# Splitting the block one-hots of a router between two engines, and moving a transpose inside a mixture block

### What is the reference?

```python
rh = silu(h @ router_w1.T)
probs = softmax(rh @ router_w2.T)            # 8 experts
rw, sel = top_k(probs, 2)
rw = rw / sum(rw)
# each expert: z, x = split(h @ in_w.T); x = causal_conv4(x) + cb
#              out = (silu(x) * silu(z)) @ out_w.T          (inner width 512)
# result = sum over the two picked experts of rw * out;  x = x + result
```

### Which lines change?

GpSimd builds only the block one-hots of the odd rows of a chunk; VectorE builds those of the even rows, each just before the slot one-hot of its row. In the mixture `turn(b + 1)` moves from the head of a block to behind `act_turn(b - 1)`, between the two halves of the convolution; `high(b + 1)` and `low(b + 1)` move behind the split of the block before's activation on ScalarE and VectorE.

```diff
@@ GpSimd, routing
-                    for k in range(CHUNK):
+                    for k in range(1, CHUNK, 2):
                         r = c * CHUNK + k
                         ins = pool.tensor_scalar(on_blk[:, c % 2, k], cols[:, 0:BLK_COLS], blk[:, r:r + 1], rows[:, r:r + 1],
                                                  ALU.is_equal, ALU.mult)
@@ VectorE, routing
                     for k in range(CHUNK):
                         r = c * CHUNK + k
+                        if k % 2 == 0:
+                            dve.tensor_scalar(on_blk[:, c % 2, k], cols[:, 0:BLK_COLS], blk[:, r:r + 1], rows[:, r:r + 1],
+                                              ALU.is_equal, ALU.mult)
                         ins = dve.tensor_scalar(on_slot[:, c % 2, k], cols[:], slot[:, r:r + 1], None, ALU.is_equal)
                     ins.then_inc(slots_made, 1)
@@ TensorE, mixture
                     before, live = base, b < NBLK
-                    if b + 1 < NBLK:
-                        turn(b + 1)
                     if live:
 ...
                         conv_in(b, base, 0)
                     if b:
                         act_turn(b - 1)
+                    if b + 1 < NBLK:
+                        turn(b + 1)
                     if live:
                         conv_in(b, base, 1)
                     if b:
@@ ScalarE, mixture
                     if b > 1:
                         evacuate(b - 2)
-                    if b + 1 < NBLK:
-                        high(b + 1)
                     if b < NBLK:
 ...
                         act.activation(a_hi[:], ps_a[:], ACT.Copy).then_inc(a_high, 1)
+                    if b + 1 < NBLK:
+                        high(b + 1)
@@ VectorE, mixture
-                    if b + 1 < NBLK:
-                        low(b + 1)
                     if b:
 ...
                         dve.tensor_tensor(a_lo[:], ps_a[:], a_hi[:].bitcast(F32), ALU.subtract).then_inc(a_low, 1)
+                    if b + 1 < NBLK:
+                        low(b + 1)
```

### What did one profiled run look like?

How to read it: one execution, slowest core, us unless ns; L and a number is a source line. 1 busy time by engine, 2 the same in 40 slices (tenths; PEclk the granted TensorE clock), 3 DMA queues, 4 the chain that set the end, 5 groups by cost and what they waited for, 6 DMA issues and landing times. The chain is left out here.

```text
span 2104.8 us, 37364 instructions
## 1 busy us (share of the span) xinstructions
PE 1827.7 (87%) x11313; PEld 1116.9 (53%) x11313; DVE 1180.5 (56%) x1522; ACT 965.9 (46%) x1862; POOL 1067.2 (51%) x1632
## 2 busy tenths in 40 slices
PE   6858999879997899999998572699999999999965
PEld 5723333333332333333332552588888888888855
DVE  6658777667875778778783645233333333333325
ACT  4514665546665566665666530233333333333324
POOL 5524434343242533535435637566666666666625
PEclk9968999989998999999999765799999999999987
DMA  4495264452635526365322730225335563544323
GB/s 160 136 155 126 83 112 154 100 139 84 116 127 112 140 81 121 119 114 152 118 96 70 289 123 1 63 64 179 84 69 195 189 195 68 191 122 140 69 65 115
DMA packets 115235, 254.47 MB, mean 121 GB/s; under 512 B 16142, under 2 KB 63956, under 8 KB 110932
## 3 DMA queue, kind: packets, MB, share of 16 engines
q1 hardware_dynamic: 88924, 205.50, 35.0%
q0 software_dynamic: 26128, 46.59, 9.7%
HBM read 167.06 MB, written 84.97 MB: 120 GB/s over the span
## 5 line engine op out<-in xcount | busy, mean ns | idle before, releaser
L818 ACT ACTIVATE at_probs<-at_ps_s 128x512 f32<-128x512 f32 (+3 forms) x1280 | 597.8, 535 | 426.8 <-PE at_ps_s L767 222.4
L842 DVE TENSOR_REDUCE at_mx<-at_ps_m 128x2 f32<-128x1024 f32 (+3 forms) x640 | 658.1, 1061 | 199.2 <-PE at_ps_m L720 102.6
L720 PE MATMUL at_ps_m<-at_k,at_q 96*128 96x512 bf16 (+3 forms) x1280 | 369.7, 362 | 61.8 <-issue 20.6
L764 PE MATMUL at_ps_s<-at_q,at_k 108*128 108x512 bf16 (+3 forms) x1280 | 372.2, 358 | 35.8 <-issue 13.8
L1464 PE MATMUL mx_ps_x<-w_buf,mx_h_hi 128*128 x1136 | 363.0, 401 | 0.0
L1423 POOL DMA_INDIRECT mx_got<-xn_d,rows_g x284 | 272.3, 959 | 94.7 <-issue 86.2
L782 PE MATMUL at_ps_o<-at_probs,at_v 128*32 128x512 f32 (+3 forms) x2560 | 303.2, 546 | 5.0 <-ACT at_o_t L826 3.9
L764 PEld LDWEIGHTS at_ps_s<-at_q,at_k 108*128 108x128 bf16 x1280 | 108.6, 98 | 363.0 <-ACT at_probs L818 251.1
L1464 PEld LDWEIGHTS mx_ps_x<-w_buf,mx_h_hi 128*128 128x128 f32 x1136 | 208.3, 188 | 44.5
L1464 PE MATMUL mx_ps_x<-w_buf,mx_h_lo 128*128 x568 | 224.8, 396 | 0.0
L668 POOL TENSOR_TENSOR at_nm<-at_nm,at_zero 128x16 bf16<-128x16 f32 x32 | 7.1, 221 | 397.0 <-DVE at_nm L848 397.0
(11 more groups left out here) (202 smaller groups left out, 2794.4 us busy)
## 6 DMA issues: line engine op xcount, KB each, us to landing
wexp<-ex_out SPq DMA_DIRECT2D x96, 512.0 KB, 2.9
w_buf<-wexp SPq DMA_DIRECT2D x32, 1536.0 KB, 14.6
ex_raw<-win_t SPq DMA_DIRECT2D x80, 256.0 KB, 4.6
ex_taps<-taps_t SPq DMA_DIRECT2D x64, 256.0 KB, 4.3
qk_parts<-pj_part SPq DMA_DIRECT2D x32, 384.0 KB, 2.7
at_q<-qk_parts SPq DMA_DIRECT2D x48, 256.0 KB, 8.9
at_k<-qk_parts SPq DMA_DIRECT2D x48, 256.0 KB, 18.4
mx_got<-xn_d,rows_g POOLq DMA_INDIRECT x284, 2.8
```

What stands on the lines that cost most here:

```text
L720: ins = pe.matmul(ps_m[:, slot, i, 0:width], qb[b][0:QK_ROWS, h, rows:rows + P], kb[b][0:QK_ROWS, h, ch * 512:ch * 512 + width], start=Tru ...
L764: ins = pe.matmul(ps_s[:, s % S_BANKS, 0:width], kb[b][0:S_ROWS, h, u * P:(u + 1) * P], qb[b][0:S_ROWS, h, q0:q0 + width], start=True, sto ...
L818: act.activation(probs[:, unit % 2, h, 0:width], ps_s[:, s % S_BANKS, 0:width], ACT.Exp, scale=SCORE_SCALE).then_inc(exped, 1)
L842: dve.tensor_reduce(mx[:, q % 2, qt, 2 * pair:2 * pair + 2, ch], ps_m[:, slot, :, 0:width], AX.X, ALU.max).then_inc(slot_read, 1)
```

### How fast was the old version?

| what | value |
|---|---|
| median of three runs | 2102.65 us (2101.76 to 2106.93) |
| the profiled execution: its own time, its span | 2106.66 us, 2104.8 us |
| whole span: TensorE, VectorE, ScalarE, GpSimd busy | 87%, 56%, 46%, 51% |
| 1277 to 1320 us (block list): TensorE, VectorE, GpSimd busy | 15.14, 15.55, 39.24 of 43 us; granted TensorE clock 0.50 |
| 1480 to 1560 us (mixture): TensorE, VectorE, ScalarE, GpSimd busy | 80.00, 27.09, 26.45, 53.10 of 80 us; granted clock 1.00 |

### What happened to the run time?

Run time went down by 1.3%.

The kernel takes 2075.23 us (2073.71 to 2078.89) against 2102.48, medians of four runs each: a ratio of 0.9869 (0.985 to 0.9888), and by that ratio 27.5 us less (23.5 to 31.5). It is faster, as forecast, but by more: 2082 was the forecast and 2077 the lower end of its range.

The account below looks back on a forecast made before the run. GpSimd's one-hots were taken to pace the block list, and TensorE to be busy without a gap in the mixture. 18.5 us from the list plus 2 from the first block made 20.5 us less: 2082 us, range 2077 to 2090.

Parts of the forecast that it names:

- The list: While the block list is built: the slower of GpSimd and VectorE sets 19.6 to 21.5 us for 39.24; 18.5 us less.
- VectorE and GpSimd slowing each other: In the block list, both engines busy throughout: a third more per operation, 7 us less gain, time 2089 us.
- The mixture: TensorE busy without a gap, so moving the transposes neither removes nor adds work; only the opening block gains, 2 us.
- Without a gap: In the mixture: TensorE is always busy, so the transposes' new place in its order changes no work there.
- The other half of the step: In the mixture: next block's rows ready about 2.4 us after the transposes, some 4 us of work behind them: no wait.
- The first block: At the mixture's start: TensorE's idle 1.9 us, waiting for the second block's gather ahead of the gate, goes; 2 us.

### Why was the prediction right in kind and too small?

The forecast was 2082 us, 20.5 us less, of which 18.5 in the list of blocks and 2 in the mixture. The kernel takes 2075.2 us, 27.5 us less (23.5 to 31.5). The main cause is the shorter list, 19.0 us by the traces (41.41 us to 22.45); the mixture gave 6.1 us (702.06 to 695.92), three times what was forecast, and that term is the one that failed. With it corrected the sum is 25.1 us and the time 2077.5 us, just inside the range that began at 2077; the last 2.4 us, which put the time outside, are found in no stage that the change touches.

**The list: right.** The step was that GpSimd sets the pace with 0.613 us per one-hot, that half of them on VectorE leaves each engine 2.45 to 2.69 us per chunk of eight rows, and that nothing else runs there, so the end moves by the same amount. It came to 2.50 us per chunk and 19.0 us in all, for 18.5 forecast. With this part of the change alone the list also took 22.5 us, the mixture stayed at 702.6, and the kernel was 22 us faster (17 to 28). One step inside it was wrong and did not matter: a block one-hot of 72 columns was priced at no more than a slot one-hot of 128 (0.224 us, 1.79 for eight). It costs 0.234 us from start to start, the slot one-hot 0.196; that the slot one-hot was priced too high made up for it.

**VectorE and GpSimd slowing each other: hardly.** The forecast named it as a loss of 7 us. A one-hot of GpSimd lasted 0.64 us in place of 0.60. From start to start, before, it took 0.58 us while VectorE stood still and 0.62 to 0.78 beside VectorE's one-hots, so the forecast's mean of 0.613 held part of the loss already. In the change it takes 0.625 us, just what VectorE needs for its three operations per pair of rows (0.234 + 2 x 0.196): the two run in step, and why is not shown. With all one-hots on VectorE and GpSimd idle, VectorE's operations cost the same to 0.01 us, and the list took 29.3 us, so GpSimd's half is worth about 7 us.

**The mixture: the step that failed.** The forecast said that TensorE works there without a gap, so that moving the transposes neither adds nor removes anything but one wait in the first block, and that GpSimd's gathers would start later within a block. "Without a gap" was read from one stretch of 80 us in which TensorE was busy for 80.00; other stretches of the same kernel, in the same view, show less. The columns are the stretch, its length, and the busy us of each engine (with the number of instructions), then granted TensorE clock, DMA share and GB/s:

```profile
1400.00:1480.00 80.00, 79.83 (x444) 67.88 (x444) 26.40 (x32) 25.85 (x40) 52.57 (x50) 1.00 0.50 150
1480.00:1560.00 80.00, 80.00 (x446) 68.29 (x445) 27.09 (x33) 26.45 (x41) 53.10 (x52) 1.00 0.32 70
1560.00:1640.00 80.00, 79.57 (x447) 67.98 (x446) 27.09 (x33) 26.17 (x41) 52.12 (x49) 1.00 0.50 151
...
1800.00:1880.00 80.00, 79.15 (x440) 67.21 (x439) 26.40 (x32) 25.85 (x40) 52.20 (x49) 1.00 0.50 150
```

The three with a gap have a DMA share of 0.50, the one without 0.32: in the former an expert's weights come in. Six blocks out of 71 were 0.4 to 1.3 us too long, 4.3 us in all, because a gather that lands after 2.7 us in a quiet stretch took 10.4 (medians) beside the weights, and up to 12.0. The Trainium skill, page "DMA: Bandwidth & Descriptors", section "Issuing engines are not separate DMA queues", says that transfers started by different engines run on the same 16 DMA engines and interleave; the trace agrees, for GpSimd's gathers and SyncE's weights, with those 2.7 and 10.4 us.

The lead of the gathers, from the issue of a block's last one to the transposes that read it, did not shrink, as the forecast's wording suggests, but grew. GpSimd's timeline of one block, before and then after:

```profile
1504.59 0.94 POOL L1428 DMA_INDIRECT mx_w_slot<-w_d,rows_w  x1 [1.76 <-ACT mx_y L1538]
1505.84 1.61 POOL L1435 DMA_INDIRECT res_d<-mx_y,rows_s  x1 [0.30 <-issue]
1507.76 0.99 POOL L1423 DMA_INDIRECT mx_got<-xn_d,rows_g  x1 [0.30 <-issue]
...
1511.56 0.95 POOL L1423 DMA_INDIRECT mx_got<-xn_d,rows_g  x1 [0.30 <-issue]
1514.28 0.94 POOL L1428 DMA_INDIRECT mx_w_slot<-w_d,rows_w  x1 [1.77 <-ACT mx_y L1538]
```

```profile
1512.38 0.99 POOL L1426 DMA_INDIRECT mx_got<-xn_d,rows_g  x1 [1.75 <-PE mx_ps_h L1460]
...
1516.18 0.94 POOL L1426 DMA_INDIRECT mx_got<-xn_d,rows_g  x1 [0.30 <-issue]
1517.43 0.94 POOL L1431 DMA_INDIRECT mx_w_slot<-w_d,rows_w  x1 [0.30 <-issue]
```

Before, the transposes that freed the buffer began at 1503.65, but GpSimd stood in line with its weight slot, which waits for ScalarE's output, and then scattered an output; the last of the four gathers went out at 1511.56, and the transposes that read it were due two blocks of 9.69 us after 1503.65, at 1523.03: 11.5 us, less than the slowest gather's 12.0. After, those two are done by the time the transposes (1511.07) free the buffer, the gathers follow at once, the last at 1516.18, due at 1511.07 + 2 x 9.675 = 1530.42: 14.2 us, more than the slowest gather of before. With the old place of the transposes and one more gather buffer, a block more of lead, the long blocks vanished as well: that shows the late gathers as their cause. (Every block took 0.06 us more there, for a reason that is open, so that kernel came to 2104.3 us.) That the 2.8 us of lead are what cured it in the change follows from these rows and from the end of the waits, and fits the size; it was not varied by itself. The transposes also no longer stand right ahead of the gate, where most of the lost time lay, and no run separates the two. With the mixture's part of the change alone the kernel was 6.9 us faster (3.8 to 9.9).

The other half of the step held, namely that the next block's rows would be split in time with the transposes in their new place. The forecast estimated some 4 us of TensorE's work behind a block's transposes; it is 4.25 us in the change (1511.86 to 1516.11), VectorE's low part ends 1.7 us before that, and no wait for it shows behind the first block.

**The first block: right in kind, its size within what the traces scatter.** The forecast gave it 2 us, the idle time in which TensorE waited for the second gather ahead of the gate. In these two traces it gave 0.8: from the first transposes to the end of the first block's convolution 15.79 us before (1332.39 to 1348.18), 14.98 after (1307.61 to 1322.59). The idle 4.25 us did become 2.58, but TensorE then ran longer at the lower of its two clocks. The same view as above, at the head of the mixture, before and after:

```profile
1338.50:1341.50 3.00, 2.90 (x10) 2.40 (x11) 0.00 (x0) 0.90 (x1) 2.39 (x3) 0.50 0.27 74
1341.50:1348.00 6.50, 6.50 (x29) 5.22 (x28) 1.23 (x1) 2.01 (x3) 4.98 (x6) 0.98 0.30 88
```

```profile
1312.00:1317.00 5.00, 4.84 (x11) 3.80 (x12) 0.00 (x0) 0.60 (x1) 3.78 (x5) 0.50 0.29 80
1317.00:1322.50 5.50, 5.50 (x28) 4.42 (x26) 1.23 (x1) 1.03 (x1) 3.83 (x5) 0.95 0.27 74
```

Some 3 us of work went by at a granted clock of 0.50 (1.2 GHz) before, some 5 us after. The forecast took the idle time as gain and left the clock out. But the clock does not rise at the same point in every run: the same stretch took 15.79, 16.04 and 17.12 us in the three traces with the transposes in the old place, and 14.54, 14.79 and 14.98 in the three with the new, so the gain lies between 0.8 and 2.6 us, 1.5 in the mean, and the forecast's 2 is not refuted.

**The rest.** The blocks that were never long went from 9.69 to 9.67 us, about 1 us over the mixture. List and mixture make 19.0 + 6.1 = 25.1 us by the traces; the 27.5 us measured hold that in their interval, and the 2.4 us between are less than what unchanged stages differ by from run to run (5.8 us between the starts of the list in the two profiled executions). Whether some of it belongs to the change is open: from the mixture's last matmul to the end the three traces with the old list have 70.4, 70.5 and 71.4 us, the three with a shorter one 68.4, 69.3 and 69.4, with the same program there, and nothing was run on it.

### What carries over to other kernels?

When one engine paces a stretch in which nothing else runs, price both sides of a split by start-to-start times and take the slower: the forecast did it with means and a bound, and got 18.5 us for 19.0. Do not price an operation by its column count: the narrower one-hot was the dearer one. Before calling a stage gapless, read every stretch of it and not one, above all those with other transfers; a prefetch needs its lead compared with the slowest landing (12.0 us here), not with the median (2.8). The lead runs from the last issue to the use, so look for what stands ahead of the issue in its engine's order, here a wait for another engine's output.

### What did the runs show of the hardware?

- On VectorE the one-hot of 72 columns with two per-partition scalars costs 0.23 us from start to start, the one of 128 columns with one scalar 0.196, both in the change and with GpSimd idle: the column count alone does not set the price. The Trainium skill, page "VectorE: DVE Perf Modes", section "The TRN2 errata — SBUF-src ops pay a fixed extra latency per instruction", in its errata-adjusted cycle table, gives 58 + columns cycles at 0.96 GHz without an acceleration; by that an estimate is 0.19 us for 128 columns, with which the trace agrees, and 0.135 for 72, with which it does not.
- The same one-hot of 72 columns on GpSimd takes 0.58 us from start to start while VectorE stands still, 0.62 to 0.78 beside VectorE's one-hots.
- The same TensorE instructions in the same order took 0.06 us more per block (9.75 against 9.69) with one more gather buffer and one more weight-slot buffer, most of it in the output product (1.42 against 1.37); that is one run, and the cause is open.
